# First attention of an audio tower: token products ahead of the context products, features in 64-column halves, the output bias last in GpSimd's list

### What is the reference?

```python
def _L0_attn_ref(x, norm1_g, norm1_b, Wq, Wkv, Wproj, bproj, ...):
    b, n, c = x.shape
    h = layer_norm(x, norm1_g, norm1_b)
    q = h @ Wq.T
    kv = h @ Wkv.T
    q, k, v = (split_heads(q), split_heads(kv), split_heads(kv))
    ...
    lout = local_attn(...)       # softmax(q k^T) v of the first head
    gout = linear_attn(gq, gk, gv)   # qs = softmax(q over d), ks = softmax(k over n), qs @ (ks^T v)
    attn = jnp.concatenate([lout, gout], axis=1)
    y = attn.transpose(0, 2, 1, 3).reshape(b, n, c) @ Wproj.T + bproj
    x = x + y
    ...
```

### What does the change do?

GpSimd's `base` (residual plus output bias) of group g leaves its place ahead of the probabilities; that of group g + 1 stands at the end of the round's list, with one for group 0 ahead of the loop. `values` and `differences` change places. TensorE's `tokens` of g + 1 moves from behind the features to ahead of the context products. In `features` each weight of 128 columns is used as two halves of 64 columns, whose results go to the two halves of the PSUM partitions.

```diff
@@ GpSimd, rest
             queries(g)
             scales(g)
-            base(g)
             probabilities(g)
             if left:
+                differences(g + 1, 1 - b)
                 values(g + 1, 1 - b)
-                differences(g + 1, 1 - b)
+                base(g + 1)
@@ GpSimd, ahead of the loop
         values(0, 0)
         differences(0, 0)
+        base(0)
         lagged(eng, TG, lambda g, b: None, rest)
@@ TensorE, features
-            eng.matmul(m.ps[:, 1, 0:HT], w_kv[:, :], xs[b][:, :], start=True, stop=True)
-            eng.matmul(m.ps[:, 1, HT:NT], w_q[:, :], xs[b][:, :], start=True, stop=True).then_inc(kvq_ps.sem, 1)
+            for n, w in enumerate((w_kv, w_q)):
+                for rows in HALVES:
+                    mm = eng.matmul(m.ps[rows, 1, n * HT:(n + 1) * HT], w[:, rows], xs[b][:, :], start=True, stop=True)
+            mm.then_inc(kvq_ps.sem, 1)
@@ TensorE, rest
                 turn_probabilities(g - 1)
+            if left:
+                tokens(g + 1, 1 - b)
+            if back:
                 context(g - 1, 1 - b)
             ...
             if left:
                 features(g + 1, 1 - b)
-                tokens(g + 1, 1 - b)
```

### Where does the old version spend its time?

The page is one execution under the profiler, slowest core; times in us unless marked ns, Lnnn a source line. Parts: engine busy times, 40 slices in busy tenths (PEclk is TensorE's granted clock), DMA queues, the critical chain, the costliest instruction groups (busy, mean ns, idle before and its releaser), DMA issues.

```text
span 934.2 us, 36718 instructions
## 1 busy us (share of the span) xinstructions
PE 874.8 (94%) x13294; PEld 646.9 (69%) x13294; DVE 701.3 (75%) x1984; ACT 633.8 (68%) x1214; POOL 518.6 (56%) x815
## 2 busy tenths in 40 slices
PE   8899988999799999999999998899999999888998
PEld 3355656777577888888888885556565666557887
DVE  6677666888575677877878877988888888895664
ACT  2456566888666677877877876777777777754544
POOL 0010126987683678787787877556565565554210
PEclk9999998999998999999999999999999999999999
DMA  7633000000000000000000000000000000000101
GB/s 161 180 69 101 1 1 2 1 0 1 1 1 2 2 4 2 0 0 0 0 0 0 0 3 2 2 2 1 0 0 0 0 0 0 1 2 14 28 22 29
DMA packets 10659, 14.89 MB, mean 16 GB/s; under 512 B 8864, under 2 KB 9120, under 8 KB 9760
## 3 DMA queue, kind: packets, MB, share of 16 engines
q1 hardware_dynamic: 10400, 13.39, 5.9%
q10 hardware_dynamic: 192, 0.59, 0.3%
HBM read 11.89 MB, written 2.10 MB: 15 GB/s over the span
## 4 chain that ended last, share of the span: by engine, by line
PE 41%; POOL 11%; issue 10%; DVE 5%; POOLq 1%; DVEq 0%
PE ps L1747 14%; PE ps L1735 13%; POOL a_sum L2189 4%; PE ps L2485 4%; PE ps L2528 3%; POOL a_sum L2191 2%; DVE a_rmax L2288 2%; DVE a_diff L2291 2%; POOL a_sum L2193 2%; POOL h L2197 1%; PE ps L2518 1%; PE ps L2251 1%; PE ps L1724 1%; PE ps L807 1%; POOL h L2178 1%
## 5 line engine op out<-in xcount | busy, mean ns | idle before, releaser
L1973 ACT ACTIVATE e_hid<-ps,cst 128x512 f32<-128x512 f32 x256 | 155.3, 688 | 54.4 <-PE ps L1735 54.3
L1670 POOL TENSOR_TENSOR e_acc<-e_acc,e_part 128x512 f32<-128x512 f32 x96 | 122.4, 1275 | 34.3 <-DVE e_part L1901 27.5
L1747 PEld LDWEIGHTS ps<-ew,e_hid 128*64 128x64 f32 x4096 | 124.8, 138 | 21.9 <-issue 10.4
L1747 PE MATMUL ps<-ew,e_hid 128*64 128x64 f32 x4096 | 133.8, 224 | 0.0
L1735 PE MATMUL ps<-e_xs,ew 64*128 64x256 f32 x1024 | 129.7, 393 | 0.0
L1901 DVE TENSOR_TENSOR e_part<-ps,e_wt 128x512 f32<-128x512 f32 x128 | 86.8, 687 | 46.1 <-PE ps L1747 38.0
L1735 PEld LDWEIGHTS ps<-e_xs,ew 64*128 64x128 f32 x1024 | 94.8, 189 | 15.6 <-issue 3.1
L2189 POOL TENSOR_TENSOR a_sum<-a_part 128x256 f32<-128x256 f32 x64 | 47.1, 736 | 79.8 <-DVE a_part L2299 79.7
L2251 PE MATMUL ps<-a_u,a_xs 64*128 64x512 f32 x256 | 72.0, 638 | 17.1 <-DVE a_diff L2291 15.2
L2344 ACT ACTIVATE a_ex<-a_diff 128x1024 f32<-128x1024 f32 x64 | 67.7, 1058 | 23.3 <-DVE a_diff L2291 23.3
L2288 DVE TENSOR_REDUCE a_rmax<-ps 128x8 f32<-128x1024 f32 x64 | 78.0, 1218 | 3.7 <-PE ps L2251 3.7
(11 more groups left out here) (284 smaller groups left out, 1965.8 us busy)
## 6 DMA issues: line engine op xcount, KB each, us to landing
x_in<-x_dram SPq DMA_DIRECT2D x12, 384.0 KB, 6.2
cst<-cst_dram SPq DMA_DIRECT2D x1, 3133.0 KB, 15.5
out_dram<-e_res SPq DMA_DIRECT2D x16, 128.0 KB, 2.0
ew<-ew_dram SPq DMA_DIRECT2D x1, 1024.0 KB, 8.3
x_in<-x_dram SPq DMA_DIRECT2D x5, 192.0 KB, 4.9
x_in<-x_dram ACTq DMA_DIRECT2D x3, 192.0 KB, 4.2
ew<-ew_dram SPq DMA_DIRECT2D x1, 512.0 KB, 9.1
cst<-cst_dram SPq DMA_DIRECT2D x1, 448.0 KB, 8.5
```

Source lines behind the costliest of these rows:

```text
L1670: eng.tensor_tensor(acc[:, :, :, :], acc[:, :, :, :], part[n % RING][:, :, :, :], ALU.add).then_inc(sum_sb.sem, 1)
L1747: mm = eng.matmul(m.ps[rows, 6 + n % 2, to:to + C], hid[e % 8][:, a:a + C], w2[:, e * C:e * C + C], start=True, stop=True)
L1973: nc.scalar.activation(hid[e % 8][:, :].rearrange("p (r t) -> p r t", r=2), m.ps[:, 4 - 2 * (n % 2):6 - 2 * (n % 2), j * 256:(j + 1) * 256 ...
```

### How long did it take before?

| what | value |
|---|---|
| time, median of 3 runs | 934.49 us (932.7 to 935.72) |
| profiled execution, its own time | 935.99 us |
| span of its trace | 934.2 us |
| PE, busy share of the span | 874.8 us (94%) |
| DVE | 701.3 us (75%) |
| ACT | 633.8 us (68%) |
| POOL | 518.6 us (56%) |
| instructions | 36,718 |

### Faster or slower?

About level: a run takes 0.21% more time than it did.

| | before | after |
|---|---|---|
| time, median | 934.91 us | 936.45 us |
| range over 20 runs | 932.7 to 935.72 | 933.96 to 939.78 |
| profiled execution, its own time | 935.99 us | 938.48 us |
| span of its trace | 934.2 us | 936.7 us |

The ratio is 1.0021, 95% interval [1.0011, 1.0031]: the change makes the kernel 1.0 to 2.9 us slower.

What follows compares the result with a forecast made beforehand. TensorE's matmul list, busy 22.95 of 23.00 us, was taken to bound rounds of the first attention. About 0.13 us a round over 14 rounds, 1.8 us, with the tail about 2.2: 934.5 - 2.2 = 932.3 us, range 928.5 to 936.5.

Steps and rivals of the forecast that it cites:

- two gains, 1.8 us in the loop and 0.5 us behind it: First attention: about 0.13 us a round over 14 rounds, 1.8 us; perhaps 0.5 us from the bias addition in the last round.
- TensorE's list sets the round: Steady rounds of the first attention: a round lasts as long as TensorE's matmul list, busy for 22.95 of 23.00 us.
- The 0.28 us between the end of the second eviction and the start of the scores takes up the later features: ScalarE's second features eviction ends at 198.34, local scores start at 198.62; that gap absorbs the later features, leaving about 0.13 us a round.
- 0.64 us less a saving of 0.1 to 0.2: TensorE's features end after the tokens, 0.64 us later less what is saved; expected saving 0.1 to 0.2 us a round.
- The halves overlap and save 0.1 to 0.2 us of TensorE's work: TensorE's features: eight half-wide instructions take about 0.9 to 1.0 us against 1.07; 0.1 to 0.2 us less work a round expected.
- The tokens fill the wait of the context products for the turned keys: TensorE in some rounds: context products wait 0.17 us for VectorE's copy of the turned keys; token products would fill that.
- the 0.17 us: Wait of TensorE's context products in some rounds for VectorE's copy of the turned keys, as the prediction read it.
- Moving the bias addition costs nothing in the loop and brings 0.5 us in the last round: GpSimd's list, 2.53 us to spare over about four rounds: moving it brings nothing in the loop, perhaps 0.5 us last round.
- The strongest way to a slower end: Halves aren't shorter, so features, evictions and local scores slip 0.12 to 0.3 us in each of 14 rounds: about 937 us.

### Why was the prediction wrong?

The prediction was 932.3 us, 2.2 us faster; the kernel took 936.45 us against 934.91, a ratio of 1.0021 [1.0011, 1.0031]. It missed in direction; the time lies at the upper edge of the range (928.5 to 936.5). Its two gains, 1.8 us in the loop and 0.5 us behind it, add up to 2.3 us, where it says 2.2.

The main cause: TensorE makes the token products ahead of the features now, so the features end later (their last matmul starts 2.14 us behind the turn of the probabilities, before 1.66 to 1.69), ScalarE's two evictions of them end later, and the local scores that wait for these start later in every round. A round went from 5.72 to 5.80 us. With the token products alone moved it was 5.99 us and the kernel 936.28 us, 1.0021 [1.0007, 1.0034] of before; with them alone put back behind the features in the changed kernel the round was 5.66 us and the kernel 934.5 us, 0.9996 [0.9986, 1.0007].

Point by point:

- *TensorE's list sets the round, since its queue is busy for 22.95 of 23.00 us, so a shorter list is a shorter round.* The first half held before, by 0.04 us only; the second half failed. In every steady round before, the local scores followed the last attention product by 0.20 us, the shortest distance in any of the kernels, so TensorE did not wait there. With the halves alone TensorE reached the tokens 0.10 us sooner in the round shown, but the round fell by 0.04 us, and from there on a ring through two engines sets it. The turned probabilities go to ScalarE, which evicts them, makes four exponentials of scores and evicts the features (2.73 us from the start of the first to the end of the last); 0.24 us later the local scores start, and behind these stand the output product and the next turns in TensorE's list (2.71 us to the next eviction of probabilities). That adds up to 5.68 us, the round of the kernel with halves alone. A busy share doesn't show how near such a ring is. The Trainium skill says in "Perfetto Trace Analysis", Identifying the Most-Contended Engine, that matmul busy time is not a good measure of how close a kernel is to its roofline, since matmuls are pipelined, and names the weight loads' busy share among what to look at instead. The trace agrees in so far as the matmuls were still busy for 22.30 of 23.00 us in the changed kernel, whose rounds wait for ScalarE, where the weight loads showed 16.78 us (73%).
- *The 0.28 us between the end of the second eviction and the start of the scores takes up the later features.* This is the step that turned the sign. Where the profile says outright that TensorE waited for that eviction, in the change and in three other kernels, the gap is 0.23 to 0.24 us, but for one round with 0.28. So 0.24 us is the time of the hand-over itself and 0.04 us was slack. The real slack lay on the other side of ScalarE: before, the first eviction started 0.84 us after the start of the last matmul of the features, and 0.50 to 0.51 us was enough in the rounds of the slower kernels, so some 0.33 us. Behind the turn of the probabilities the features moved by more than that, 0.45 to 0.48 us with the halves and 0.65 to 0.68 us without, and what was left over went into ScalarE's chain, which with the halves grew by 0.09 us in one round and by 0.16 to 0.17 in the next. The prediction's own numbers gave this away: 0.64 us less a saving of 0.1 to 0.2 is more than 0.28 us, but the remainder was put at nothing.
- *The halves overlap and save 0.1 to 0.2 us of TensorE's work.* Right. From the first context product to the last matmul of the features it is 0.94 us in the change and 1.13 us with the wide form, before as well as with the tokens alone moved; with the halves alone it is 1.00 to 1.08 us. This saving offset much of the tokens' price. Without it the round was 5.99 us, with it 5.80.
- *The tokens fill the wait of the context products for the turned keys.* There was next to nothing to fill. The context products started 0.53 to 0.56 us behind the turn of the probabilities before, and the token products in their place 0.56 us behind it; the 0.17 us was idle time of the weight loads, not of the matmuls. With the context put back ahead of the tokens and the features still last, the features ended later still, the kernel took 938.43 us and a round 5.96 us, so it is the features' place that counts.
- *Moving the bias addition costs nothing in the loop and brings 0.5 us in the last round.* In the loop nearly right: 5.808 and 5.804 us a round without and with GpSimd's new order, though by itself that order made the round 0.03 us longer (5.746). In the last rounds it costs instead. The bias addition meets one of VectorE's small normalization instructions of 128x48 in each of two rounds, and one of 0.21 us lasts 0.72. In the first of these rounds ScalarE then waits 0.95 to 1.07 us for VectorE's local maxima in place of 0.55 to 0.63. The step between the last two products of local scores is 6.74 to 6.90 us in four kernels with the bias addition last and 6.28 to 6.47 in four without. The mean difference is (6.47+6.33+6.28+6.29)/4 = 6.34 against (6.78+6.90+6.76+6.74)/4 = 6.80, or 0.45 us, and the second encounter comes behind it. What the bias addition's place and what the exchange of values and differences have to do with it was not separated.
- *The strongest way to a slower end: features, evictions and scores slip by 0.12 to 0.3 us a round.* The mechanism was the right one, tied to the wrong condition. It was made to hang on halves that don't get shorter; they did get shorter, and the slip came all the same, at 0.09 us a round.

The sum as measured: from the fourth product of local scores to the sixteenth, all at a granted clock of 1.00, the change takes 70.87 us and the kernel before 69.36, so 1.51 us more. Of that 0.86 us lie in ten rounds, 0.31 us in the last step, and 0.35 us in the one step ahead of the ten rounds, which is 6.06 us long in place of 5.71 (with the tokens alone moved 6.24, with them put back 5.66; why it is more than in the later rounds stays open). The second encounter adds up to 0.5 us behind the last product: 1.5 to 2.0 us against 1.0 to 2.9 measured. The part of the tail is shown in the traces and not in the times: with GpSimd's order alone the same twelve steps took 70.06 us, 0.70 more than before, and the ratio was 1.0003 [0.9987, 1.0019].

### What carries over to other kernels?

In a software-pipelined loop place first on an engine what another engine waits for next, and work with slack behind it; here 0.64 us of matmuls without urgency ahead of the urgent ones cost up to 0.27 us a round. A gap between the end of a producer and the start of its consumer is slack only as far as it is wider than the same gap in a round in which the profile names that wait: here 0.28 against 0.24 us. Where a chain runs through two engines, look for the slack at both ends of it, and compare the move with it: here 0.33 us against 0.45 us or more. And an instruction that is moved within the list of an engine off the path still meets others in time: look at what the neighbour engine runs where it lands, also in the loop's last rounds.

### What did the runs show of the hardware?

- Two 64-column halves of a weight against 256 moving columns of float32 ran side by side: in the change their matmuls start in pairs 0.22 us apart, two pairs for a weight, so 0.44 us. The 128-column form has the same pace of 0.22 us from its second matmul on; only the step behind its first one is longer, 0.32 us, which makes the 0.54 us between the two weights. So a pair of halves goes at the pace of one wide matmul, and only that first step was saved.
- A VectorE instruction with two SBUF operands, on 128x48 elements, lasted 0.72, 0.69, 0.71 and 0.71 us in place of 0.21 where it coincided with GpSimd's 0.64 us addition in SBUF: it ended 0.06 to 0.07 us after the addition. The Trainium skill states it in "SBUF — State Buffer", Who interferes with whom: a VectorE instruction with two SBUF inputs contends with a GpSimd instruction that reads SBUF, and the ports that they share are an exclusive lock. The traces agree in four kernels (0.72 us in the change, 0.69 with GpSimd's order alone, 0.71 with the context first and with the tokens put back).
- From the end of ScalarE's eviction to the matmul that needs it there lay 0.23 to 0.28 us in the steady rounds of this kernel, 0.23 or 0.24 in all but one of the rounds in which the profile marks the wait.
